# Key-value sums with the weighted keys as stationary tile, diagonal bands of 128 keys, and 128-row score pieces

### What is the reference?

```python
xn = _layernorm(x, axis=-1)
# attention, on xn
scores = jnp.einsum('bnhd,bmhd->bhnm', q, k) / jnp.sqrt(jnp.float32(Dh))
scores = jnp.where(causal, scores, neg)
terrace_allowed = causal & ((dblk == 0) | (dblk == 1))     # own segment and the one before
att_t = softmax(where(terrace_allowed, scores, neg)); out_t = att_t @ v
att = softmax(scores)
pcs = (att.reshape(b, H, r, seg, L) * exp(index_decays)).sum(axis=-2)   # one row per segment
w = scan over segments: carry * mega + pcs;  w = w / (w.sum(axis=-1) + NOISE_EPS)
kv = jnp.einsum('bhrs,bshd,bshe->brhde', w, k, v)          # 32 weighted sums of 64 x 64 per head
out_lin = jnp.einsum('brlhd,brhde->bhrle', qc, kv)
s = (tw * out_t + (1.0 - tw) * out_lin) @ Wc.T
# feed-forward part, on xn
g = silu((silu(xn @ wg.T) * (xn @ wu.T)) @ wd.T)
x = x + s * g
```

### What does the change do?

Seven things change together.

1. Score pieces: the 64 rows of q and k are no longer loaded twice into the two halves of the partitions. The lower 64 rows hold q and k, the upper 64 rows a constant pattern, so that one matmul of 128 rows gives score plus mask. The matmul that added the mask is gone.
2. Bands: a band has 128 keys for each block of 128 queries, stored apart for even and odd segments, in two units of eight bands.
3. The transposes of the band weights come in two units of eight instead of four units of four and four.
4. kv sums: VectorE multiplies k by the weights (not v), the product is the stationary tile (128 x 128, two segments), and v moves, 64 columns.
5. y takes even segments at PSUM partitions 0 to 63 and odd ones at 64 to 127; a shifted copy of v (vsh) is loaded for this.
6. The segment sums take one more small matmul per band.
7. The chunks of the last stage consist of two runs of 64 rows, so x, g and out move by two transfers a chunk.

```diff
-         (5, 2, "T", 2, 0), (6, 0, "H", 14, 1), (7, 1, "W", 1, 0), (8, 2, "H", 2, 0), (9, 0, "H", 13, 0),
-         (10, 1, "H", 13, 1), (11, 2, "T", 3, 0), (12, 0, "H", 12, 0), (13, 2, "H", 12, 1), (14, 1, "H", 3, 0),
...
+         (5, 2, "T", 1, 0), (6, 0, "H", 14, 1), (8, 2, "H", 2, 0), (9, 0, "H", 13, 0), (10, 1, "H", 13, 1),
+         (12, 0, "H", 12, 0), (13, 2, "H", 12, 1), (14, 1, "H", 3, 0),
+         (15, 0, "W", 1, 0), (16, 1, "H", 11, 0), (17, 2, "H", 11, 1), (18, 0, "H", 10, 0), (19, 1, "H", 5, 0),
+         (20, 2, "H", 4, 0), (22, 1, "H", 9, 0), (23, 2, "H", 10, 1), (24, 0, "H", 6, 0),
+         (25, 2, "T", 0, 0), (26, 1, "H", 8, 0), (27, 2, "H", 9, 1), (28, 0, "H", 7, 0)]
...
 def kw_table():
     for m in range(16):
-        out.append((1, m, max(16, 2 * m + 1), 7 + m // 2, 9 + m // 2))
+        out.append((1, m, max(16, 2 * m), 7 + m // 2, 9 + m // 2))
     for m in range(8):
-        out.append((0, m, 0 if m == 0 else 2 * m + 1, 17 + m // 2, 23 + m // 4))
+        out.append((0, m, 2 * m, 17 + m // 2, 23 + m // 4))
...
 def pe_piece
         for k in range((w + 511) // 512):
-            rb = 64 * k
             e = min(512, w - 512 * k)
-            mm = t.matmul(ps[:, 512 * k:512 * k + e], qd[rb:rb + 64, 128 * c:128 * c + 128],
-                          kd[rb:rb + 64, m0 + 512 * k:m0 + 512 * k + e], start=True,
-                          stop=not (masked and 512 * k + e == w))
-        if masked:
-            rb = 64 * ((w - 1) // 512)
-            mm = t.matmul(ps[:, w - 64:w], self.hu_sb[rb:rb + 64, :], self.hm_sb[rb:rb + 64, :], start=False, stop=True)
+            mm = t.matmul(ps[:, 512 * k:512 * k + e], self.qd[n % 2][:, 128 * c:128 * c + 128],
+                          self.kd[n % 2][:, m0 + 512 * k:m0 + 512 * k + e], start=True, stop=True)
...
 def pe_window
+        for kk in range(8):
+            c = PERM[8 * g + kk]
+            o, c0 = 128 * kk, 128 * c
+            t.matmul(ps[64:128, o:o + 128], q[:, c0 + 64:c0 + 128], k[:, c0:c0 + 128], start=kk % 4 == 0, stop=False,
+                     tile_position=(0, 64))
+            t.matmul(ps[0:64, o:o + 64], q[:, c0:c0 + 64], k[:, c0:c0 + 64], start=kk % 4 == 0, stop=False,
+                     tile_position=(0, 0))
+            t.matmul(ps[0:64, o + 64:o + 128], (q[:, c0:c0 + 64] if c > 0 else self.id_sb[0:64, 0:64]),
+                     (k[:, c0 - 64:c0] if c > 0 else self.neg_sb[0:64, :]), start=False, stop=False,
+                     tile_position=(0, 0))
...
 def pe_ewt
-        for kk in range(4):
-            mm = t.matmul(self.ps_pb[:, 192 * kk + 64:192 * kk + 192], src[:, 256 * kk + 128:256 * kk + 256],
+        for kk in range(8):
+            mm = t.matmul(self.ps_pb[:, 128 * kk:128 * kk + 128], self.Ews[:, 128 * kk:128 * kk + 128],
                           self.id_sb, start=True, stop=True, is_transpose=True)
...
 def pe_second
-            if lo < b0 + 8:
-                mm = t.matmul(self.ps_m[0:64, 64 * (lo - b0):512], kt, self.vwb[n % NVB][:, 64 * (lo - b0):512],
-                              start=M == 0, stop=M == 8 * jp + 3)
-            l1 = max(lo, b0 + 8)
-            mm = t.matmul(self.ps_m[64:128, 64 * (l1 - b0 - 8):512], kt, self.vwb[n % NVB][:, 64 * (l1 - b0):1024],
-                          start=M == 0, stop=M == 8 * jp + 7, tile_position=(0, 64))
+            v = self.v[p % 2][:, 128 * M + vo:128 * M + vo + 64]
+            for j in range(lo // 2, 8 * jp + 8):
+                j0 = j - 8 * jp
+                mm = t.matmul(self.ps_m[:, 64 * j0:64 * j0 + 64], self.kwb[n % NKB][:, 128 * j0:128 * j0 + 128], v,
+                              start=M == 0 and j0 == 0, stop=M == 8 * jp + 7)
...
 def sp_heads (loads of a head)
-        for half in range(2):
-            sy.dma_start(out=self.qd[j][64 * half:64 * half + 64, :],
-                         in_=self.qD[b, p, r0:r0 + 64, :]).then_inc(s["ld%d" % j], 16)
-            sy.dma_start(out=self.kd[j][64 * half:64 * half + 64, :],
-                         in_=self.kD[b, p, r0:r0 + 64, :]).then_inc(s["ld%d" % j], 16)
+        sy.dma_start(out=self.qd[j][0:64, :], in_=self.qD[b, p, r0:r0 + 64, :]).then_inc(s["ld%d" % j], 16)
+        sy.dma_start(out=self.kd[j][0:64, :], in_=self.kD[b, p, r0:r0 + 64, :]).then_inc(s["ld%d" % j], 16)
```

More of the change, by code:

```diff
@@ L53, in pcs_table, with call_at @@
         if c > 0:
-            out.append((pos, 2, (c - 1) % 4, (c - 1) // 4, 0, c - 1))
-        out.append((pos, 3, c % 4, c // 4, 1, c))
-    return out
+            out.append((pos, "prev", (c - 1) % 4, (c - 1) // 4, 0, c - 1))
+        out.append((pos, "even", c % 4, c // 4, 0, c))
+        out.append((pos, "odd", c % 4, c // 4, 0, c))
+    return out
+def call_at(region, pos):
+    return CW * region + 30 + 32 * pos - 2 * PERM[pos]
 PCS = pcs_table()
@@ L259, in _alloc_sbuf @@
         self.E = carve(E_LEN + 384, BF16)
[L260 to L263, removed]
+        self.Ew = carve(16 * 128, BF16)
+        self.Ews = carve(1024, BF16)
+        self.vsh = [carve(L, BF16) for _ in range(2)]
+        self.EwT = carve(3 * 1024, BF16)
         self.pcs_sb = carve(512, BF16)
         self.w2 = carve(1024, BF16)
-        self.vwb = [carve(1024, BF16) for _ in range(NVB)]
+        self.kwb = [carve(1024, BF16) for _ in range(NKB)]
         self.kv_sb = [carve(512, BF16) for _ in range(2)]
         self.y_st = [carve(512, BF16) for _ in range(2)]
+        self.nmin = carve(8, F32)
+        self.diff = [carve(24, F32) for i in range(2)]
+        self.f = [carve(24, F32) for i in range(2)]
+        self.facc = carve(24, F32)
+        self.fr = carve(24, F32)
+        self.rr = carve(16, F32)
         assert self.at <= x_at
@@ L401, in pool_main @@
                         self.pool_wd(g, 1)
[L402 to L405, removed]
+                if i < 16 and hs == 20:
+                    self.pool_ews(g, n, 0)
+                if i > 0 and hs == 1:
+                    self.pool_ews(g, n - 1, 1)
                 if i == 16 and hs == 4:
@@ L412, in ewt_at, with pool_ews @@
     def ewt_at(self, n, q):
-        return 768 * (q + 4 * (n % 2) if q < 2 else q)
-    def pool_ews(self, g, b, n, q):
+        return 2048 if q == 1 else 1024 * (n % 2)
+    def pool_ews(self, g, n, q):
         s = self.sem
[L419 to L427, removed]
+        g.wait_ge(s["rt"], 2 * n + q + 1)
+        if 2 * n + q > 0:
+            g.wait_ge(s["ewt"], 2 * n + q)
+        g.tensor_tensor(out=self.Ews.rearrange("p (c m) -> p c m", c=8),
+                        in0=self.Ew[:, 1024 * q:1024 * q + 1024].rearrange("p (c m) -> p c m", c=8),
+                        in1=self.rt[q].unsqueeze(2).broadcast_to([128, 8, 128]),
+                        op=ALU.mult).then_inc(s["ews"], 1)
     def pool_ffn(self, g, b, i, hs):
@@ L503, in sp_program @@
                         for k in range(4):
-                            sy.wait_ge(s["fo%d" % k], 32 * b)
+                            sy.wait_ge(s["fo%d" % k], 64 * b)
+                    for t in range(2):
+                        sy.dma_start(out=self.qd[t][64:128, :], in_=self.c_qm).then_inc(s["qkm"], 16)
+                        sy.dma_start(out=self.kd[t][64:128, :], in_=self.c_km).then_inc(s["qkm"], 16)
                     sy.wait_ge(s["sq0"], 48 * (8 * b + 5))
@@ L540, in x_count, with out_rows @@
         return b * len(range(lc % 6, NCH, 6)) + lc // 6 + 1
+    def out_rows(self, u):
+        lc = self.out_chunk(u)
+        jp, par, i = lc // 8, lc // 4 % 2, lc % 4
+        return [64 * (16 * jp + 4 * i + 2 * k + par) for k in range(2)]
     def sp_xf(self, sy, b, u):
         s = self.sem
-        lc = self.out_chunk(u)
         if u >= 8:
-            sy.wait_ge(s["fo%d" % (u % 8)], 16 * (2 * b + u // 8))
-        sy.dma_start(out=self.xf[u % 8], in_=self.x[b, lc * 128:lc * 128 + 128, :]).then_inc(s["fx%d" % (u % 8)], 16)
+            sy.wait_ge(s["fo%d" % (u % 8)], 32 * (2 * b + u // 8))
+        for k, t0 in enumerate(self.out_rows(u)):
+            sy.dma_start(out=self.xf[u % 8][64 * k:64 * k + 64, :],
+                         in_=self.x[b, t0:t0 + 64, :]).then_inc(s["fx%d" % (u % 8)], 16)
     def sp_gf(self, sy, b, u):
         s = self.sem
-        lc = self.out_chunk(u)
         if u >= 4:
@@ L557, in sp_gf @@
                 sy.wait_ge(s["go%d" % j], 16 * 16 * (b + 1))
-        sy.dma_start(out=self.gf[u % 4], in_=self.gD[b, lc * 128:lc * 128 + 128, :]).then_inc(s["fg%d" % (u % 4)], 16)
+        for k, t0 in enumerate(self.out_rows(u)):
+            sy.dma_start(out=self.gf[u % 4][64 * k:64 * k + 64, :],
+                         in_=self.gD[b, t0:t0 + 64, :]).then_inc(s["fg%d" % (u % 4)], 16)
     def out_chunk(self, u):
@@ L651, in sp_main @@
                         self.sp_yf(sy, b, k)
+                if i == 16 and c == 14:
+                    sy.wait_ge(s["y"], 2 * H * (b + 1))
+                    for j in range(2):
+                        sy.wait_ge(s["go%d" % j], 16 * 16 * (b + 1))
+                    for u in range(2, 4):
```

(65 more changed lines are left out.)

235 lines of the change are left out of this document (97 added, 138 removed), and 3 rows, old and new, of the table UNITS.

### Where does the old version spend its time?

The page is one execution under the profiler, slowest core; times in us unless marked ns, Lnnn a source line. Parts: engine busy times, 40 slices in busy tenths (PEclk is TensorE's granted clock), DMA queues, the critical chain, the costliest instruction groups (busy, mean ns, idle before and its releaser), DMA issues.

```text
span 2640.7 us, 53722 instructions; the slowest of 8 cores (2622.1 to 2640.7 us)
## 1 busy us (share of the span) xinstructions
PE 2345.1 (89%) x17760; PEld 1005.4 (38%) x17760; DVE 1635.2 (62%) x2919; ACT 1338.6 (51%) x3235; POOL 340.0 (13%) x279
## 2 busy tenths in 40 slices
PE   4897799899999999997869979999999999999977
PEld 2443333333334333333335433433333333433333
DVE  5333687477767767883434227776786788577622
ACT  2235566366656656663113346665665566566510
POOL 0000121110010111001230001011001101110115
PEclk9997899899999999998989979999999999999988
DMA  8896986653345435425695463444434433344158
GB/s 211 196 255 152 218 212 160 148 147 119 104 127 154 131 111 162 117 69 146 232 320 202 160 161 113 135 121 149 128 102 139 133 117 102 120 154 126 64 177 271
DMA packets 174124, 407.05 MB, mean 154 GB/s; under 512 B 50976, under 2 KB 81952, under 8 KB 172192
## 3 DMA queue, kind: packets, MB, share of 16 engines
q1 hardware_dynamic: 141744, 330.19, 41.9%
q0 software_dynamic: 14384, 37.76, 8.1%
q10 hardware_dynamic: 17728, 35.66, 4.3%
HBM read 323.85 MB, written 109.05 MB: 164 GB/s over the span
## 4 chain that ended last, share of the span: by engine, by line
PE 52%; DVE 18%; issue 11%; DMA 11%; ACT 6%; ACTq 1%; DVEq 1%; SPq 0%; POOL 0%; POOLq 0%
PE ps_xy L1654 13%; PE ps_xy L1675 12%; DVE nm L1177 6%; DVE pool L1272 6%; PE ps_s L1398 4%; PE ps_s L1413 3%; DMA pool<-scr_wd 3%; PE ps_pm L1540 2%; PE ps_xy L1398 2%; PE ps_s L1510 2%; ACT pool L884 2%; DMA kD<-pool 2%; PE ps_s L1497 2%; PE ps_pm L1590 2%; DVE nm L1167 1%
## 5 line engine op out<-in xcount | busy, mean ns | idle before, releaser
L1654 PE MATMUL ps_xy<-pool 128*128 128x512 bf16 x3072 | 794.2, 382 | 33.5 <-DVE pool L1287 21.8
L895 ACT ACTIVATE pool<-ps_s,nm 128x1024 bf16<-128x1024 f32 (+4 forms) x480 | 478.4, 997 | 417.7 <-DVE nm L1177 413.3
L1177 DVE TENSOR_REDUCE nm<-ps_s 128x1 f32<-128x1024 f32 (+4 forms) x480 | 510.0, 1063 | 159.8 <-PE ps_s L1515 142.5
L1675 PE MATMUL ps_xy<-pool 128*128 128x512 bf16 x1536 | 381.0, 388 | 56.0 <-DMA pool<-scr_wd 30.7
L1272 DVE TENSOR_TENSOR pool<-pool 128x1024 bf16<-128x1024 bf16 (+8 forms) x768 | 365.6, 518 | 26.5 <-PE ps_pm L1593 21.9
L1654 PEld LDWEIGHTS ps_xy<-pool 128*128 128x128 bf16 x3072 | 247.1, 98 | 348.6 <-issue 145.7
L423 POOL TENSOR_TENSOR pool<-pool,rt 128x768 bf16<-128x768 bf16 x128 | 191.0, 1508 | 1289.5 <-DVE rt L1228 1289.2
L884 ACT ACTIVATE pool<-ps_s,nm 128x192 bf16<-128x192 f32 x512 | 208.6, 419 | 196.9 <-DVE nm L1167 193.9
L1287 DVE SCALAR_TENSOR_TENSOR pool<-pool,ps_xy 128x512 f32<-128x512 f32 x192 | 132.0, 687 | 171.1 <-ACT pool L962 163.4
L1510 PE MATMUL ps_s<-pool 64*128 64x512 bf16 (+3 forms) x928 | 190.1, 373 | 40.8 <-ACT pool L884 33.7
L1675 PEld LDWEIGHTS ps_xy<-pool 128*128 128x128 bf16 x1536 | 135.2, 99 | 234.5 <-issue 105.7
(11 more groups left out here) (125 smaller groups left out, 2707.5 us busy)
## 6 DMA issues: line engine op xcount, KB each, us to landing
pool<-scr_gu SPq DMA_DIRECT2D x168, 512.0 KB, 3.7
pool<-scr_wd SPq DMA_DIRECT2D x56, 768.0 KB, 8.8
pool<-x SPq DMA_DIRECT2D x44, 512.0 KB, 8.8
pool<-qD SPq DMA_DIRECT2D x64, 256.0 KB, 6.3
pool<-kD SPq DMA_DIRECT2D x64, 256.0 KB, 7.3
pool<-qtD SPq DMA_DIRECT2D x64, 256.0 KB, 8.7
out<-pool ACTq DMA_DIRECT2D x32, 512.0 KB, 8.8
pool<-wguT POOLq DMA_DIRECT2D x24, 512.0 KB, 10.4
```

The costliest lines, as they stand in the source:

```text
L895: a.activation(out=self.E[:, e0:e0 + w], in_=self.ring[sl][:, 0:w], func=AF.Exp, bias=self.nm[hp][:, j:j + 1], accum_out=self.acc[hp][:, j ...
L1177: ch.did(v.tensor_reduce(out=self.nm[n % 2][:, j:j + 1], in_=self.ring[sl][:, 0:w], axis=AXX, op=ALU.max, negate=True), s["mx"], NPC * n + ...
L1654: mm = t.matmul(ps, self.wgu[U % NWG][:, 1024 * part + 128 * dc:1024 * part + 128 * dc + 128], self.xb[:, 512 * dc:512 * dc + 512], start= ...
L1675: mm = t.matmul(ps, self.h[:, 512 * hc + 128 * tc:512 * hc + 128 * tc + 128], self.wd[:, 512 * hc:512 * hc + 512], start=hc == 0, stop=hc ...
```

### How long did it take before?

| what | value |
|---|---|
| time, median of 3 runs | 2637.62 us (2637.1 to 2793.78) |
| span of the profiled execution (slowest core) | 2640.7 us |
| spans of the 8 cores | 2622.1 to 2640.7 us |
| mean granted TensorE clock, die 0 and die 1 | 0.964 and 0.965 |
| PE busy (matmuls) | 2345.1 us, 89% |
| VectorE busy | 1635.2 us, 62% |
| ScalarE busy | 1338.6 us, 51% |
| GpSimd busy | 340.0 us, 13% |
| chain that ended last | PE 52%, DVE 18%, issue 11%, DMA 11%, ACT 6% |

### Did it help?

The kernel needs nearly the same time, 0.49% more.

The changed kernel takes 2650.19 us (median of 5 runs), the kernel before 2637.1 us. The ratio is 1.0049, 95% interval 1.0033 to 1.0065: slower by half a per cent, where 2490 us had been forecast. Executions in which one die (four of the cores) ran at a lower clock are left out of this and all later ratios.

The account below looks back on a forecast made before the run. TensorE was taken to bound the head stage; terms of 90 (pieces), 40 (transposes), 40 (kv sums) and 30 us (bands, y, segment sums) sum to 200, less a quarter as waits: 150 us less, 2490 us, 8 in 10 between 2410 and 2590.

Parts of the forecast that it names:

- TensorE bounds the head stage ... about a quarter should return as waits: Head stage: TensorE, 89% busy, sets the time; of 200 us saved a quarter returns as VectorE and ScalarE waits, 150 less.
- the sum: Head stage, 32 heads: the forecast's savings on TensorE's timeline added together, 200 us.
- The cost of changing tiles: Between feed-forward matmuls and score pieces: changing to a 64-row tile costs about 0.1 us, changing back as much.
- the total for the pieces: Score pieces in the heads: about 2.8 us less over the 24 pieces of a head, 90 us in all.
- The kv sums: kv matmuls in the heads: 4352 at 40 ns take 174 us against 215.5 busy now, about 40 less.
- the transposes: Band weight transposes: sixteen half-height ones and eight tile changes go, about 1.3 us a head, 40 us.
- the rest: Bands, y and segment sums together in the heads: perhaps 30 us less, an estimate by columns.
- The feared pace: kv sums: 98 ns weight loads pace every small matmul, 426 us, 211 more; kernel 2690 us; chance of slower 0.05.
- VectorE's work shrinks only a little: Heads: VectorE's and ScalarE's work per head shrinks only a little, so about a quarter of the saving returns as waits.

### Why was the prediction wrong?

The forecast was 2490 us: 200 us off TensorE, a quarter of it back as waits. Measured were 2650 us against 2637, 0.5% slower (ratio 1.0049, 1.0033 to 1.0065). (The heads are the stage of 32 attention heads in which the change acts; a head is laid out over 32 half steps.)

**The step that failed: "TensorE bounds the head stage ... about a quarter should return as waits".** TensorE was 89% busy, and work taken from the busiest engine was counted as time. TensorE did lose 139 us (2344.2 to 2204.7 on core 0), but the heads became only 5.6 us shorter (2031.1 to 2025.5, mean of the cores), and its waits there rose by 134 us (186 to 320 on core 0): 70 more for VectorE, 60 more for ScalarE. So nearly all came back, and not a quarter. VectorE's work did not shrink (about 712 us in the heads of a sequence before, 714 after), and in nearly half of each head (half steps 8 to 22, 28 of 61 us) it was busy for about 0.9 of the time in both kernels. The runs that show it: with VectorE's products of keys (before: values) and weights halved and TensorE's work untouched, the kernel before gained 69 us and the changed one 103. With the products halved and ScalarE's row sums of the bands left out, the heads of the changed kernel are 67.9 us shorter than those of the kernel before with the same cuts, against 5.6 with all work in place. So the main cause is that the saved TensorE time ran into work of VectorE and ScalarE that each head hands on in a fixed order. Not VectorE alone: relieving it alone brings out 44.1 us. A slightly lower granted clock of the changed kernel in the heads (0.966 against 0.970) is a smaller part, by an estimate from the spread between cores some 10 us; why it is lower is open.

**The last stage was not in the sum at all.** The new order of rows in y was not followed to the end of the kernel. There two late loads of g (the feed-forward part's result) make the transfer queue reach the barrier at the end of the heads late, and transfers go in runs of 64 rows: 17.0 us (10.7 before the first matmul with Wc, 6.3 in those matmuls), which turn the heads' gain of 5.6 into a loss. With both undone, 13.6 of them came back in the trace.

**The cost of changing tiles was right, the total for the pieces was not.** That the change to a 64-row tile and back costs 0.1 us each was read rightly, and it is gone: in the changed kernel six feed-forward matmuls run into a piece in 1.30 us (1809.62 to 1810.92), not 1.40. The Trainium skill's page "TensorEngine Tiling (Array Packing)", section "Key Properties", says that a change of the tiling mode drains TensorE; the trace agrees, with those 0.1 us. But 90 us were forecast for the pieces, for 24 of them in a head where there are 22, and with the pieces alone put back TensorE's busy time rose by 32 us (2198.2 to 2230.5, core 7). Busy time counts the modelled tail of a matmul ahead of each wait, and the changed kernel waits more. From start to start, over the pieces that no wait interrupts and at full clock, the pieces of a head and the changes of tile around them take 8.8 us before (core 0) and 6.9 after, medians by width: 1.8 us a head or 58 in all, and that too is well under 90. Pieces of up to 384 columns gain 0.23 us each, those of 1024 columns nothing and those of 896 lose 0.06. Timeline of the changed kernel, TensorE, core 4:

```profile
1805.04 0.48 PE L1594 MATMUL ps_pm<-pool 128*128 128x64 bf16 x11
1805.36 1.46 PE L1672 MATMUL ps_xy<-pool 128*128 128x512 bf16 x6
...
1809.62 1.46 PE L1672 MATMUL ps_xy<-pool 128*128 128x512 bf16 x6
1810.92 0.33 PE L1519 MATMUL ps_pm<-pool 128*128 128x384 bf16 x1
1811.08 1.46 PE L1672 MATMUL ps_xy<-pool 128*128 128x512 bf16 x6
1812.37 0.59 PE L1519 MATMUL ps_s<-pool 128*128 128x512 bf16 x2
1812.81 1.46 PE L1672 MATMUL ps_xy<-pool 128*128 128x512 bf16 x6
```

A piece of 384 columns takes 0.16 us (1810.92 to 1811.08) and one of 1024 takes 0.44, both as forecast; what was over-counted is the sum over a head.

**The kv sums, the transposes and the rest were right on TensorE.** Eleven matmuls of the key-value (kv) sums take 0.32 us (1805.04 to 1805.36), 29 ns each, and by their share of TensorE's time the kv sums fell by 42 us on core 0 (40 forecast), the transposes by 33 (40), and bands, y and segment sums by 34 (30). The feared pace, every small matmul held up by a whole weight load of 98 ns, did not come: loads still show 99 ns each, but they overlap, and 4352 of them are busy for only 173.5 us together.

**"VectorE's work shrinks only a little" was too kind.** It did not shrink (1635.2 us in both); ScalarE's did, from 1338.6 to 1262.5. The band maxima fell from 119.8 to 77.7 us, but the products rose from 365.6 to 422.7, of which some 21 us would be their 6% more elements. The rest is mainly the collision with GpSimd described at the end.

### What carries over to other kernels?

When engines hand work on in a fixed order, do not price a cut by the busiest engine's share: look in each stretch of the period at which other engine is nearly full, and halve that engine's work in both kernels. Such a pair of runs tells whether a saving has a way to the end. Compare the granted clock of the two runs before a price is read from them: here two of the seven experiments ran 0.005 to 0.01 lower. When a change permutes the rows of a result, follow it to the last stage: a wait in a transfer queue ahead of a barrier holds every engine.

### What did the runs show of the hardware?

**VectorE operations with both inputs in SBUF can stop while GpSimd multiplies.** In the changed kernel the products with 384 elements took 1131 ns on average, those with 512 only 418, from the groups of VectorE by form:

```profile
L1281 DVE TENSOR_TENSOR pool<-pool 128x384 bf16<-128x384 bf16 x64 | 72.4, 1131 | 0.0
...
L1281 DVE TENSOR_TENSOR pool<-pool 128x512 bf16<-128x512 bf16 x64 | 26.8, 418 | 0.0
```

Half of those with 384 run just behind the small operation (L1238) that starts GpSimd's scaling of the bands. Timeline of VectorE, core 4, and then of GpSimd (the x2 is one product of 512 elements and one of 384):

```profile
1878.85 0.22 DVE L1238 TENSOR_SCALAR rt<-pool,tw_col 128x8 f32<-128x8 f32 x1
1878.97 2.41 DVE L1281 TENSOR_TENSOR pool<-pool 128x512 bf16<-128x512 bf16 x2
1881.48 0.69 DVE L1306 TENSOR_TENSOR pool<-pool,ps_xy 128x512 bf16<-128x512 f32 x1
```

```profile
1879.27 1.89 POOL L418 TENSOR_TENSOR pool<-pool,rt 128x1024 bf16<-128x1024 bf16 x1 [35.55 <-DVE rt L1238]
```

By the usual lengths (0.35 and 0.42 us) the pair should take about 0.75 us, and it takes 2.41; it ends 0.2 us after GpSimd's 1.89 us. That is some 1.6 us a head, 50 us in all, in the stretch where VectorE is 96% busy. The kernel before lost about as much, some 43 us by the same comparison on core 0 (small operations and the products of 192 elements beside its own GpSimd work), so it does not tell the two kernels apart, and no run took it away. There a product with one input in PSUM was not held up: it took 0.69 us beside a GpSimd multiply (1880.49, core 3), as elsewhere. The Trainium skill's page "SBUF — State Buffer", section "Who interferes with whom", says that a VectorE instruction with two SBUF inputs contends with a GpSimd instruction that reads SBUF; the trace agrees, with 2.41 us for a pair of such products.

**A full 128 x 128 weight load and a matmul of 64 columns take 29 ns in a stream** (eleven in 0.32 us), against 60 ns for a transpose of 128 columns (four in 0.24 us in the kernel before): the 99 ns of a load did not set the pace even with 64 columns.
